# Graph message passing with a routed feed-forward block on one core: node sums and gates in two parts, and a shorter last block of sorted keys

## The chip, the core and the metric

The kernel runs on one core of one Trainium2 chip. A core has TensorE (matrix products into PSUM), VectorE, ScalarE, GpSimd and SyncE; transfers run on 16 DMA engines that are started from the queues of SyncE, ScalarE or GpSimd. The metric is the device time of one execution in microseconds, lower is better. All times inside the trace count from the start of the span.

## The reference

The input x has 6250 nodes with 256 features; `src` and `dst` are 200,000 edges. The result is computed in two residual steps:

```
x = x + segment_sum((layernorm(x) @ W.T + b)[dst], src)          # first step
xn = layernorm(x)
h  = xn @ W_gat;  a_src, a_dst = sums of h with att_src, att_dst per head (4 heads)
e  = leaky_relu(a_src[s] + a_dst[d]);  alpha = softmax of e over the edges of each d
agg = segment_sum(h[s] * alpha) + b_gat                          # 131072 edges and a loop per node
scores = layernorm(agg) averaged over heads  -> 4 experts, top 2, softmax over the two
x = x + sum over experts of gate[e] * (gelu(xn @ W1[e] + b1[e]) @ W2[e] + b2[e])
```

The change concerns the second step: the softmax sums per node, the gates, and the last sum over experts.

## The kernel before

Nodes are held in 49 tiles of 128 (`NB`); the last tile has 106 nodes (`TAIL`). The first 2300 us (the "common part") sort the edges, gather rows of `h_d` (line 649, 1564 gathers, GpSimd) and add them with matrix products.

Then the experts and the router run side by side. TensorE and ScalarE work through 12 chunks of four tiles (`NCH`) and four experts each; SyncE stores each expert's output to `y_d`. Meanwhile the sorted keys of the second edge list are worked off: 128 partitions with `TG` columns each. They are cut into 36 blocks (12 chunks times `GG` = 3) of `GW` = 30 columns. For each column GpSimd issues one indirect gather of 128 rows of the table (line 664, in `gather_block`). VectorE's `router_block` then runs scans over the block's columns (lines 1470 to 1501): it hands differences to ScalarE (`block_expo`), which answers with exponentials (line 843, inside `expert_chunk`, so ScalarE's expert work of the next expert stands behind it), and SyncE stores the block's running sums to `sums_d` (line 552). Expert 3 of the last chunk comes behind the exponentials of block 35.

After the last block GpSimd waits until the blocks are stored, and gathers for each of the 49 tiles the row of `sums_d` at which each node's run ends (line 678, 49 indirect gathers into `nsum`). At the same time VectorE, TensorE and ScalarE work out what is carried over from partition to partition (`tails`, lines 1514 to 1540, which ends with `m_carried`). VectorE then waits for all 49 gathers (line 1543) and works out the gates for all 49 tiles in about 87 small instructions over `[128, 49 x something]` (lines 1548 to 1605), with three short answers from ScalarE (lines 851, 853, 855).

Last comes `combine`, for each pair of tiles: eight instructions (line 1615) of 256 columns that multiply an expert's output with the gate and add it to `nodes`. The outputs of a pair (1 MB) are loaded from `y_d` into one of `FR` = 6 slots, which lie in the space of `weights` and `gathered` (line 565); the loop over 24 pairs goes in fours of six. When a pair is done SyncE stores it to `out` (line 570) and loads the pair six further on into its slot. `done` is a helper of VectorE: the instruction raises a semaphore and the next one waits for it.

Of the kernel before, what the change touches and what calls it, by code (L numbers as in the profile page):

```python
# [75 lines left out]
def gnn_ffn_kernel(nc, x, src, dst, gnn_W, gnn_b, W_gat, att_src, att_dst, b_gat, ln_gamma, ln_beta,  # L76
# [50 lines left out]
    TG = GW * GG * NCH  # L127
    BLOCK_WAITS = 9
    NS = FEAT + HEADS
# [3 lines left out]
    with ctx:  # L133
# [135 lines left out]
        edge_idx = sb("edge_idx", [P, TG], I32)  # L269
# [82 lines left out]
        spill_ready, spill_done, node_sums_in = s("spill_ready"), s("spill_done"), s("node_sums_in")  # L352
# [85 lines left out]
        def _(sp):  # L438
# [101 lines left out]
            def expert_outputs(i, start, tiles, next_start, blocks):  # L540

                for e in range(EXP):
                    if e == EXP - 1 and next_start is not None:
                        sp.wait_ge(up_done, (i + 1) * EXP * FC)
                        load_chunk(next_start, CHT)
                    sp.wait_ge(y_copied, EXP * i + e + 1)
                    sp.dma_start(y_d[bass.ds(start * P, tiles * P), e, :].rearrange("(n p) c -> p n c", p=P),
                                 yst[:, e % 2, 0:tiles, :]).then_inc(y_stored[e % 2], 16)
                    if blocks and e < GG:
                        k = (i - 1) * GG + e  # L550
                        sp.wait_ge(block_summed, k + 1)
                        sp.dma_start(sums_d.rearrange("(p t) f -> p t f", p=P)[:, bass.ds(k * GW, GW), :],
                                     edge_ring[:, e, :, :]).then_inc(block_stored[e], 16)
# [35 lines left out]
        def _(pool):  # L589
# [68 lines left out]
            def gather_block(i, g, first):  # L658
# [4 lines left out]
                for q in range(GW):  # L663
# [4 lines left out]
            for g in range(GG):  # L668
                gather_block(0, g, True)
# [7 lines left out]
            for n in range(NB):  # L677
                nc.gpsimd.indirect_dma_start(  # L678
                    nsum[:, n, :], None, sums_d[:, :],
                    bass.IndirectOffsetOnAxis(ap=end_idx[:, n:n + 1], axis=0)).then_inc(node_sums_in, 16)  # L680

        @block.scalar
        def _(act):
# [166 lines left out]
            act.wait_ge(share_expo, 1)  # L850
            nc.scalar.activation(shares, shares, ACT.Exp).then_inc(share_exp, 1)
            act.wait_ge(rvar_ready, 1)
            nc.scalar.activation(nv[1], nv[1], ACT.Sqrt).then_inc(rstd_in, 1)
            act.wait_ge(d_ready, 1)
            nc.scalar.activation(nv[13], nv[12], ACT.Exp).then_inc(dexp_ready, 1)
# [192 lines left out]
        def _(dve):  # L1048
# [265 lines left out]
            def route_flags():  # L1314
# [5 lines left out]
                done(V.tensor_scalar(edge_idx[:, :], key2[:, 0:TG], FIELD, None, ALU.bitwise_and))  # L1320
                V.tensor_copy(head_node[:, :], head_i[:, 1:3])
                V.tensor_scalar_min(head_i[:, 0:1], head_i[:, 0:1], N - 1)
                V.tensor_scalar_min(edge_idx[:, :], edge_idx[:, :], N - 1)
# [129 lines left out]
            over_heads = lambda a: a.unsqueeze(2).to_broadcast([P, GW, HEADS])  # L1453

            def router_block(i, g, more):

                k = i * GG + g
                waits = [0]
# [7 lines left out]
                rows = edge_ring[:, g, :, :]  # L1466
                dve.wait_ge(gat_in[g], (i + 1) * (16 * GW))
                if more:
                    V.tensor_copy(gat_slot[:, g, :], edge_idx[:, bass.ds((k + GG) * GW, GW)]).then_inc(slot_ready, 1)  # L1469
                V.tensor_copy(b_first, starts[:, bass.ds(k * GW, GW)])  # L1470
                V.tensor_scalar(b_reset, starts[:, bass.ds(k * GW, GW)], NEG, None, ALU.mult)
                after(V.tensor_copy(b_in, inside[:, bass.ds(k * GW, GW)]))

                after(V.tensor_tensor(rows[:, :, FEAT + HEADS:ROW], rows[:, :, FEAT + HEADS:ROW], over_heads(b_first), ALU.mult))
                for h in range(HEADS):
                    last = V.tensor_tensor_scan(e_blk[:, :, h], b_in, rows[:, :, FEAT + HEADS + h], carry_dst[:, h:h + 1], ALU.mult, ALU.add)
                after(last)
                after(V.tensor_copy(carry_dst, e_blk[:, GW - 1, :]))

                after(V.tensor_tensor(e_blk, e_blk, rows[:, :, FEAT:FEAT + HEADS], ALU.add))  # L1480
                after(V.scalar_tensor_tensor(out=e_blk, in0=e_blk, scalar=0.2, in1=e_blk, op0=ALU.mult, op1=ALU.max))
                for h in range(HEADS):
                    last = V.tensor_tensor_scan(m_run[:, 1:GW + 1, h], b_reset, e_blk[:, :, h], m_run[:, 0, h:h + 1], ALU.add, ALU.max)
                after(last)
                V.tensor_tensor(expo[:, :, 0:HEADS], e_blk, m_run[:, 1:GW + 1, :], ALU.subtract)
                V.tensor_tensor(expo[:, :, HEADS:2 * HEADS], m_run[:, 0:GW, :], m_run[:, 1:GW + 1, :], ALU.subtract).then_inc(block_expo, 1)
                dve.wait_ge(block_exp, k + 1)
                V.tensor_copy(rows[:, :, NS:ROW], m_run[:, 1:GW + 1, :])
                V.tensor_copy(m_run[:, 0, :], m_run[:, GW, :])
                for h in range(HEADS):  # L1490
                    V.tensor_tensor(rows[:, :, h * EXP:(h + 1) * EXP], rows[:, :, h * EXP:(h + 1) * EXP],
                                    expo[:, :, h].unsqueeze(2).to_broadcast([P, GW, EXP]), ALU.mult)
                V.tensor_copy(rows[:, :, FEAT:NS], expo[:, :, 0:HEADS])

                after(V.scalar_tensor_tensor(out=keep, in0=expo[:, :, HEADS:2 * HEADS], scalar=1.0, in1=over_heads(b_in),
                                             op0=ALU.min, op1=ALU.mult))
                for f in range(NS):
                    head = f // EXP if f < FEAT else f - FEAT
                    last = V.tensor_tensor_scan(rows[:, :, f], keep[:, :, head], rows[:, :, f], carry_sum[:, f:f + 1], ALU.mult, ALU.add)  # L1499
                after(last)  # L1500
                V.tensor_copy(carry_sum, rows[:, GW - 1, 0:NS]).then_inc(block_summed, 1)
# [7 lines left out]
            for g in range(GG):  # L1509
                router_block(NCH - 1, g, False)  # L1510
# [32 lines left out]
            dve.wait_ge(node_sums_in, 16 * NB)  # L1543
            n4 = lambda a: a.rearrange("p (n h e) -> p n h e", h=HEADS, e=EXP)
            n3 = lambda a: a.rearrange("p (n f) -> p n f", f=FEAT)
            over_n = lambda a: a.unsqueeze(1).to_broadcast([P, NB, FEAT])
            over_f = lambda a: a.unsqueeze(2).to_broadcast([P, NB, FEAT])
            done(V.tensor_tensor(m_node, nsum[:, :, NS:ROW], m_carried, ALU.max))
            V.tensor_tensor(shares[:, 0, :, :], nsum[:, :, NS:ROW], m_node, ALU.subtract)
            V.tensor_tensor(shares[:, 1, :, :], m_carried, m_node, ALU.subtract).then_inc(share_expo, 1)  # L1550
            dve.wait_ge(share_exp, 1)
            for part, val in enumerate((nsum, carried)):
                for h in range(HEADS):
                    V.tensor_tensor(val[:, :, h * EXP:(h + 1) * EXP], val[:, :, h * EXP:(h + 1) * EXP],
                                    shares[:, part, :, h].unsqueeze(2).to_broadcast([P, NB, EXP]), ALU.mult)
                last = V.tensor_tensor(val[:, :, FEAT:NS], val[:, :, FEAT:NS], shares[:, part, :, :], ALU.mult)
            done(last)
            done(V.tensor_tensor(nsum[:, :, 0:NS], nsum[:, :, 0:NS], carried[:, :, 0:NS], ALU.add))
            done(V.tensor_scalar_add(den, nsum[:, :, FEAT:NS], 1e-16))
            done(V.reciprocal(den, den))  # L1560
            for h in range(HEADS):
                last = V.tensor_tensor(n4(nw[0])[:, :, h, :], nsum[:, :, h * EXP:(h + 1) * EXP],
                                       den[:, :, h].unsqueeze(2).to_broadcast([P, NB, EXP]), ALU.mult)
            done(last)
            done(V.tensor_tensor(n3(nw[0]), n3(nw[0]), over_n(gpar[:, 0, :]), ALU.add))
            done(V.tensor_reduce(nv[0], n3(nw[0]), axis=AX.X, op=ALU.add))
            done(V.tensor_scalar(nv[0], nv[0], 1.0 / FEAT, None, ALU.mult))
            done(V.tensor_tensor(n3(nw[1]), n3(nw[0]), over_f(nv[0]), ALU.subtract))
            done(V.tensor_tensor(nw[2], nw[1], nw[1], ALU.mult))
            done(V.tensor_reduce(nv[1], n3(nw[2]), axis=AX.X, op=ALU.add))  # L1570
            V.tensor_scalar(nv[1], nv[1], 1.0 / FEAT, EPS, ALU.mult, ALU.add).then_inc(rvar_ready, 1)
            dve.wait_ge(rstd_in, 1)
            done(V.reciprocal(nv[2], nv[1]))
            done(V.tensor_tensor(n3(nw[1]), n3(nw[1]), over_f(nv[2]), ALU.mult))
            done(V.tensor_tensor(n3(nw[1]), n3(nw[1]), over_n(gpar[:, 1, :]), ALU.mult))
            done(V.tensor_tensor(n3(nw[1]), n3(nw[1]), over_n(gpar[:, 2, :]), ALU.add))
            for e in range(EXP):
                last = V.tensor_reduce(score[e], n4(nw[1])[:, :, :, e], axis=AX.X, op=ALU.add)
            done(last)
            for e in range(EXP):  # L1580
# [64 lines left out]
```

## Time and profile before

| | |
|---|---|
| median of 3 runs | 3856.17 us (3854.86 to 3868.43) |
| profiled execution, its own time | 3862.1 us |
| its span | 3860.3 us |
| TensorE busy | 2502.2 us (65%) |
| VectorE busy | 1902.9 us (49%) |
| ScalarE busy | 1212.0 us (31%) |
| GpSimd busy | 2744.4 us (71%) |
| mean granted TensorE clock | 0.813 |

The busy shares are averages over stages with different limits; what an edit is worth is read from the stage in which it lies. PEclk in a row is the clock granted to TensorE as a share of 2.4 GHz, so 0.50 is 1.2 GHz.

### The profile page before, as it was taken

The numbers are of one execution on the slowest core, as the hardware profiler recorded it, in microseconds if no ns is written. First come the engines' busy times: TensorE is split into PE (matmuls) and PEld (weight loads), VectorE is DVE, ScalarE is ACT, GpSimd is POOL, SyncE is SP. The second block draws the span as 40 slices with busy tenths as digits, with TensorE's granted clock in tenths as the row PEclk, the third lists the DMA queues.
The fourth block names the chain that finished last, engine by engine and source line by source line (L and its number), as shares of the span: only waits on it lengthen the run. The fifth ranks groups of instructions, "written<-read, shape, count | busy, mean of one in ns | idle before, by whom it ended". The sixth has DMA issues, their size and how long they took to land.

```text
span 3860.3 us, 48490 instructions
## 1 busy us (share of the span) xinstructions
PE 2502.2 (65%) x8325; PEld 1524.6 (39%) x8325; DVE 1902.9 (49%) x5189; ACT 1212.0 (31%) x3767; POOL 2744.4 (71%) x2767
## 2 busy tenths in 40 slices
PE   3767677676667666667776648776666767566720
PEld 2444444444444444444444425443333434333410
DVE  8767777875555555555555453323122222222139
ACT  4354444343333433343433303222122222212210
POOL 3467777777777777777777747777777777777740
PEclk8878888888887888887788778998888888888955
DMA  4133333344444444444444433222222222221226
GB/s 156 45 102 106 106 105 105 105 110 111 110 112 111 112 111 110 111 112 111 112 111 109 125 88 89 49 49 39 43 43 39 43 45 44 43 43 38 45 81 267
DMA packets 189927, 346.82 MB, mean 90 GB/s; under 512 B 56588, under 2 KB 122437, under 8 KB 189744
## 3 DMA queue, kind: packets, MB, share of 16 engines
q0 software_dynamic: 111232, 238.27, 26.1%
q1 hardware_dynamic: 77248, 105.31, 7.9%
q8 instruction: 76, 1.25, 0.1%
q10 hardware_dynamic: 1264, 1.11, 0.1%
q14 instruction: 107, 0.88, 0.1%
HBM read 284.26 MB, written 60.26 MB: 89 GB/s over the span
## 4 chain that ended last, share of the span: by engine, by line
POOL 46%; DMA 22%; issue 19%; DVE 5%; SPq 4%; PE 3%; ACT 1%; DVEq 0%; POOLq 0%; ACTq 0%
POOL big L664 26%; DMA gathered<-h_d,big 22%; POOL gathered L649 18%; SPq L495 4%; POOL big L678 1%; PE ps L898 1%; DVE big L1615 1%; PE ps L977 1%; ACT junk L710 1%; DVE big L1091 0%; DVE big L1081 0%; DVE big L1092 0%; DVE big L1082 0%; PE ps L887 0%; DVE stats L1239 0%
## 5 line engine op out<-in xcount | busy, mean ns | idle before, releaser
L649 POOL DMA_INDIRECT gathered<-h_d,big x1564 | 1587.0, 1015 | 488.6 <-issue 325.0
L977 PE MATMUL ps<-gathered,mid 128*128 x3512 | 1330.8, 518 | 609.0 <-SPq L492 411.0
L664 POOL DMA_INDIRECT big<-tab_d,big x1080 | 1029.4, 953 | 329.3 <-issue 329.3
L977 PEld LDWEIGHTS ps<-gathered,mid 128*128 128x128 f32 x3512 | 752.7, 237 | 997.1 <-issue 857.9
L1350 DVE TENSOR_TENSOR big<-big,ps 128x280 f32 x878 | 389.3, 443 | 814.7 <-PE ps L977 804.5
L1015 PE MATMUL ps<-late,weights 128*128 128x512 f32 (+1 forms) x832 | 412.4, 647 | 402.3 <-ACT gathered L834 395.1
L791 ACT ACTIVATE oh_hi<-digit_axis,big 128x64 bf16<-128x64 f32 x1024 | 350.6, 342 | 679.1 <-PE ps L983 678.0
L1333 DVE SCALAR_TENSOR_TENSOR mid<-ps,big,step_rows 128x256 f32<-128x256 f32 x878 | 421.8, 481 | 14.9 <-DVE late L1199 0.5
L1024 PE MATMUL ps<-weights,gathered 128*128 128x256 f32 x1568 | 390.8, 392 | 39.2 <-ACT gathered L834 39.2
L1015 PEld LDWEIGHTS ps<-late,weights 128*128 128x128 f32 x832 | 167.4, 216 | 623.5 <-ACT gathered L834 425.5
L1469 DVE COPY big<-edge_idx 128x30 int32 x33 | 6.4, 195 | 814.7 <-DMA big<-tab_d,big 814.7
L792 ACT ACTIVATE oh_lo<-digit_axis,big 128x128 bf16<-128x128 f32 x1024 | 398.1, 389 | 0.0
L1024 PEld LDWEIGHTS ps<-weights,gathered 128*128 128x128 f32 x1568 | 281.7, 189 | 158.6 <-ACT gathered L834 80.4
L839 ACT ACTIVATE mid<-ps 128x1024 f32<-128x1024 f32 (+1 forms) x52 | 50.7, 975 | 509.7 <-PE ps L1025 509.7
L786 ACT ACTIVATE step_rows<-big 128x2 f32 x878 | 168.4, 194 | 116.0 <-issue 52.4
L1081 DVE TENSOR_TENSOR big<-big 128x576 f32<-128x576 f32 (+1 forms) x301 | 200.0, 664 | 3.5 <-ACT big L691 0.5
L1082 DVE TENSOR_TENSOR big<-big 128x576 f32<-128x576 f32 (+1 forms) x301 | 197.8, 657 | 0.0
L834 ACT ACTIVATE gathered<-ps,b1s 128x512 f32<-128x512 f32 (+1 forms) x208 | 134.0, 662 | 198.6 <-PE ps L1015 197.7
L983 PE MATMUL ps<-oh_hi,oh_lo 128*128 128x64 bf16 x1024 | 174.8, 210 | 0.0
L983 PEld LDWEIGHTS ps<-oh_hi,oh_lo 128*128 128x128 bf16 x1024 | 116.1, 113 | 101.9 <-issue 22.8
L693 ACT ACTIVATE big<-ps 128x512 f32<-128x512 f32 x45 | 26.9, 599 | 402.5 <-PE ps L920 225.6
L1499 DVE TENSOR_TENSOR_SCAN big<-big 128x30 f32<-128x30 f32 x720 | 149.8, 289 | 1.3
(287 smaller groups left out, 1760.9 us busy)
## 6 DMA issues: line engine op xcount, KB each, us to landing
gathered<-h_d,big POOLq DMA_INDIRECT x1564, 2.8
y_d<-mid SPq DMA_DIRECT2D x48, 512.0 KB, 3.0
big<-tab_d,big POOLq DMA_INDIRECT x1080, 2.4
weights<-y_d SPq DMA_DIRECT2D x16, 1024.0 KB, 8.0
sums_d<-big SPq DMA_DIRECT2D x36, 360.0 KB, 2.4
gathered<-y_d SPq DMA_DIRECT2D x8, 1024.0 KB, 8.2
h_d<-gathered SPq DMA_DIRECT2D x25, 280.0 KB, 2.3
xT_d<-gathered SPq DMA_DIRECT2D x25, 256.0 KB, 2.1
```

Source lines behind the costliest of these rows:

```text
L649: nc.gpsimd.indirect_dma_start(gathered[:, n % RING, t, :], None, h_d[:, :], bass.IndirectOffsetOnAxis(ap=tile_cols[c][:, at:at + 1], axis ...
L664: nc.gpsimd.indirect_dma_start(edge_ring[:, g, q, :], None, tab_d[:, :], bass.IndirectOffsetOnAxis(ap=gat_slot[:, g, q:q + 1], axis=0)).th ...
L791: nc.scalar.activation(oh_hi[:, q % HQ, :], digit_axis[:, 0:64], ACT.Sign, bias=dig_hi[:, q:q + 1])
L792: nc.scalar.activation(oh_lo[:, q % HQ, :], digit_axis[:, :], ACT.Sign, bias=dig_lo[:, q:q + 1]).then_inc(digit_ready, 1)
L977: last = nc.tensor.matmul(ps_step[k % PRING], onehot[:, k % RING, t, :], flat[:, bass.ds(slot + t * DX, DX)], start=(t == 0), stop=(t == W ...
L983: nc.tensor.matmul(ps_hist, oh_lo[:, q % HQ, :], oh_hi[:, q % HQ, :], start=False, stop=False).then_inc(digit_done, 1)
L1015: last = nc.tensor.matmul(bank(f % 2)[:, 0:T], w1s[:, e, k, f * P:(f + 1) * P], xc[:, 0:tiles, k * P:(k + 1) * P], start=(k == 0), stop=(k ...
L1024: nc.tensor.matmul(y, hidden[:, e % 2, f, n * P:(n + 1) * P], w2s[:, e, f, :], start=(f == 0), stop=False)
L1081: V.tensor_tensor(tlo, lo, hi, ALU.min)
L1082: done(V.tensor_tensor(thi, lo, hi, ALU.max))
L1333: V.scalar_tensor_tensor(out=onehot[:, k % RING, :, :], in0=ps_iota.unsqueeze(1).to_broadcast([P, WIN, P]), scalar=block_base[:, k:k + 1], ...
L1350: V.tensor_tensor(nodes[:, bass.ds(col, DX)], nodes[:, bass.ds(col, DX)], ps_step[k % PRING], ALU.add).then_inc(step_added, 1)
```

## The change

The keys fill 1073 columns of each partition exactly (131072 edges and 49 x 128 marks, over 128). `TG` is now 1073 and not 36 x 30 = 1080, and the last block has 23 columns (`LAST_W`). The last turn of GpSimd's loop over chunks is written out, because its last block has another width. `edge_idx` keeps its size, and its unused columns are set to 0.

The node sums are gathered under two semaphores, the first for tiles 0 to 15 and the second for tiles 16 to 48. The gates become a function `gates(m)` that is called for each part and works on that part's slices. Between the two calls the first six pairs (tiles 0 to 11) are combined, written out and not in the loop. ScalarE's three answers are given twice.

```
-    TG = GW * GG * NCH
+    TG = (E2 + P * MARKS) // P
+    LAST_W = TG - GW * (GG * NCH - 1)
+    block_width = lambda i, g: LAST_W if i == NCH - 1 and g == GG - 1 else GW
+    NODE_PARTS = (0, 16, NB)
...
-                for q in range(GW):
+                for q in range(width):
...
-            with pool.Fori(1, NCH) as i:
+            with pool.Fori(1, NCH - 1) as i:
                 for g in range(GG):
-                    gather_block(i, g, False)
+                    gather_block(i, g, GW, False)
+            for g in range(GG):
+                gather_block(NCH - 1, g, block_width(NCH - 1, g), False)
...
-            for n in range(NB):
-                nc.gpsimd.indirect_dma_start(
-                    nsum[:, n, :], None, sums_d[:, :],
-                    bass.IndirectOffsetOnAxis(ap=end_idx[:, n:n + 1], axis=0)).then_inc(node_sums_in, 16)
+            for m in range(2):
+                for n in range(NODE_PARTS[m], NODE_PARTS[m + 1]):
+                    nc.gpsimd.indirect_dma_start(
+                        nsum[:, n, :], None, sums_d[:, :],
+                        bass.IndirectOffsetOnAxis(ap=end_idx[:, n:n + 1], axis=0)).then_inc(node_sums_in[m], 16)
...
-            act.wait_ge(share_expo, 1)
-            nc.scalar.activation(shares, shares, ACT.Exp).then_inc(share_exp, 1)
...
+            for m in range(2):
+                part = slice(NODE_PARTS[m], NODE_PARTS[m + 1])
+                act.wait_ge(share_expo, m + 1)
+                nc.scalar.activation(shares[:, :, part, :], shares[:, :, part, :], ACT.Exp).then_inc(share_exp, 1)
...
-            dve.wait_ge(node_sums_in, 16 * NB)
...
+            def gates(m):
+                part = slice(NODE_PARTS[m], NODE_PARTS[m + 1])
+                count = NODE_PARTS[m + 1] - NODE_PARTS[m]
...
+                dve.wait_ge(node_sums_in[m], 16 * count)
...
-            with dve.Fori(0, PAIRS // FR) as i:
+            assert 2 * FR <= NODE_PARTS[1]
+            gates(0)
+            for j in range(FR):
+                combine(j, j, 1, P, 2)
+            gates(1)
+            with dve.Fori(1, PAIRS // FR) as i:
                 for j in range(FR):
                     combine(i * FR + j, j, i + 1, P, 2)
             combine(PAIRS, 0, PAIRS // FR + 1, TAIL, 1)
```

The body of `gates(m)` is that of lines 1548 to 1605, on slices. `router_block` gets an argument `width` and works on `0:width` of its buffers; the store of a block takes `width` columns.

## Rows read from the trace of the kernel before

**Rows 1.** The page: busy time by engine, and the chain by line.
```profile
PE 2502.2 (65%) x8325; PEld 1524.6 (39%) x8325; DVE 1902.9 (49%) x5189; ACT 1212.0 (31%) x3767; POOL 2744.4 (71%) x2767
...
POOL big L664 26%; DMA gathered<-h_d,big 22%; POOL gathered L649 18%; SPq L495 4%; POOL big L678 1%; PE ps L898 1%; DVE big L1615 1%; PE ps L977 1%; ACT junk L710 1%; DVE big L1091 0%; DVE big L1081 0%; DVE big L1092 0%; DVE big L1082 0%; PE ps L887 0%; DVE stats L1239 0%
```

**Rows 2.** GpSimd's timeline: start us, us, engine, line, operation, [idle before, releaser].
```profile
3659.09 0.95 POOL L664 DMA_INDIRECT big<-tab_d,big  x1 [0.30 <-issue]
...
3667.85 0.95 POOL L664 DMA_INDIRECT big<-tab_d,big  x1 [0.30 <-issue]
3683.44 0.95 POOL L678 DMA_INDIRECT big<-sums_d,end_idx  x1 [14.64 <-DMA sums_d<-big]
...
3702.56 0.95 POOL L678 DMA_INDIRECT big<-sums_d,end_idx  x1 [0.30 <-issue]
...
3743.83 0.94 POOL L678 DMA_INDIRECT big<-sums_d,end_idx  x1 [0.30 <-issue]
```

**Rows 3.** VectorE's timeline from the last block to the pairs.
```profile
3694.64 0.68 DVE L1519 COPY step_iota<-ps 20x512 f32<-20x512 f32 x1 [13.84 <-PE ps L1034]
...
3706.59 0.36 DVE L1540 TENSOR_TENSOR big<-big 128x196 f32<-128x196 f32 x1
3746.27 0.36 DVE L1548 TENSOR_TENSOR big<-big 128x196 f32<-128x196 f32 x1 [39.31 <-DMA big<-sums_d,end_idx]
...
3777.49 12.76 DVE L1615 SCALAR_TENSOR_TENSOR big<-weights,big 128x256 f32 x32 [0.48 <-DVE big L1605]
...
3796.66 12.76 DVE L1615 SCALAR_TENSOR_TENSOR big<-weights,big 128x256 f32 x32
```

**Rows 4.** TensorE's timeline, expert 3 of the last chunk.
```profile
3676.52 6.50 PE L1015 MATMUL ps<-late,weights 128*128 128x512 f32 x8 [16.32 <-ACT gathered L834]
3683.81 1.99 PE L1024 MATMUL ps<-weights,gathered 128*128 128x256 f32 x8 [0.78 <-ACT gathered L834]
```

**Rows 5.** Two stretches by windows, TensorE alone: us, busy, PEclk, DMA share, GB/s.
```profile
3665.10:3682.20 17.10, 5.68 (x7) 0.50 0.10 25
3682.20:3699.30 17.10, 11.93 (x48) 1.00 0.20 40
```

**Rows 6.** SyncE's timeline, the first loads of y.
```profile
3698.18 2.29 SPq L565 DMA_DIRECT2D weights<-y_d  x4
```

**Rows 7.** Line 565 over the whole span, landing of its transfers.
```profile
DMA to landing us min/median/max: 5.6/8.1/16.0
```

**Rows 8.** VectorE's timeline, instructions of the gates.
```profile
3746.67 0.36 DVE L1549 TENSOR_TENSOR big<-big 128x196 f32<-128x196 f32 x1
3746.95 0.36 DVE L1550 TENSOR_TENSOR big<-big 128x196 f32<-128x196 f32 x1
...
3752.36 1.38 DVE L1560 RECIPROCAL big<-big 128x196 f32<-128x196 f32 x1
...
3755.00 0.97 DVE L1565 TENSOR_TENSOR big<-big,gpar 128x784 f32<-128x784 f32 x1
3756.01 0.97 DVE L1566 TENSOR_REDUCE big<-big 128x49 f32<-128x784 f32 x1
...
3771.14 0.21 DVE L1595 SCALAR_TENSOR_TENSOR big<-big 128x49 f32<-128x49 f32 x1
```

**Rows 9.** Landing of line 678's gathers: issued 3705 to 3712; all 49.
```profile
DMA to landing us min/median/max: 5.3/5.5/5.6
...
DMA to landing us min/median/max: 2.2/2.4/6.5
```

**Rows 10.** Two stretches of the common part, all engines.
```profile
700.00:750.00 50.00, 35.54 (x130) 22.93 (x129) 37.73 (x76) 19.95 (x81) 39.33 (x36) 0.81 0.39 104
2200.00:2250.00 50.00, 33.24 (x99) 19.94 (x100) 18.50 (x44) 4.87 (x24) 37.81 (x40) 0.83 0.44 115
```

**Rows 11.** A stretch of six pairs, all engines.
```profile
3815.80:3835.00 19.20, 0.00 (x0) 0.00 (x0) 19.11 (x49) 0.00 (x0) 0.00 (x0) 0.50 1.04 412
```

**Rows 12.** Line 649's gathers: duration ns min/median/max.
```profile
L649 POOL DMA_INDIRECT gathered<-h_d,big x1564: 945/949/1911, 208.8 to 2271.3; - x196
```

More of the change, by code:

```diff
@@ L1452, in _, with router_block @@
             done(V.tensor_copy(carry_dst, head_row[:, FEAT + HEADS:ROW]))
-            over_heads = lambda a: a.unsqueeze(2).to_broadcast([P, GW, HEADS])
-            def router_block(i, g, more):
+            def router_block(i, g, more, width=GW):
                 k = i * GG + g
+                over_heads = lambda a: a.unsqueeze(2).to_broadcast([P, width, HEADS])
+                first, reset, going = b_first[:, 0:width], b_reset[:, 0:width], b_in[:, 0:width]
+                scores, exps, kept = e_blk[:, 0:width, :], expo[:, 0:width, :], keep[:, 0:width, :]
                 waits = [0]
@@ L1464, in after @@
                     dve.wait_ge(block_steps, k * BLOCK_WAITS + waits[0])
[L1466 to L1467 removed]
+                rows = edge_ring[:, g, 0:width, :]
+                dve.wait_ge(gat_in[g], i * (16 * GW) + 16 * width)
                 if more:
                     V.tensor_copy(gat_slot[:, g, :], edge_idx[:, bass.ds((k + GG) * GW, GW)]).then_inc(slot_ready, 1)
[L1470 removed]
@@ L1471, in router_block @@
-                V.tensor_scalar(b_reset, starts[:, bass.ds(k * GW, GW)], NEG, None, ALU.mult)
-                after(V.tensor_copy(b_in, inside[:, bass.ds(k * GW, GW)]))
-                after(V.tensor_tensor(rows[:, :, FEAT + HEADS:ROW], rows[:, :, FEAT + HEADS:ROW], over_heads(b_first), ALU.mult))
+                V.tensor_copy(first, starts[:, bass.ds(k * GW, width)])
+                V.tensor_scalar(reset, starts[:, bass.ds(k * GW, width)], NEG, None, ALU.mult)
+                after(V.tensor_copy(going, inside[:, bass.ds(k * GW, width)]))
@@ L1475, in router_block @@
+                after(V.tensor_tensor(rows[:, :, FEAT + HEADS:ROW], rows[:, :, FEAT + HEADS:ROW], over_heads(first), ALU.mult))
                 for h in range(HEADS):
-                    last = V.tensor_tensor_scan(e_blk[:, :, h], b_in, rows[:, :, FEAT + HEADS + h], carry_dst[:, h:h + 1], ALU.mult, ALU.add)
+                    last = V.tensor_tensor_scan(scores[:, :, h], going, rows[:, :, FEAT + HEADS + h], carry_dst[:, h:h + 1], ALU.mult, ALU.add)
                 after(last)
-                after(V.tensor_copy(carry_dst, e_blk[:, GW - 1, :]))
@@ L1480, in router_block @@
-                after(V.tensor_tensor(e_blk, e_blk, rows[:, :, FEAT:FEAT + HEADS], ALU.add))
-                after(V.scalar_tensor_tensor(out=e_blk, in0=e_blk, scalar=0.2, in1=e_blk, op0=ALU.mult, op1=ALU.max))
+                after(V.tensor_copy(carry_dst, scores[:, width - 1, :]))
+                after(V.tensor_tensor(scores, scores, rows[:, :, FEAT:FEAT + HEADS], ALU.add))
+                after(V.scalar_tensor_tensor(out=scores, in0=scores, scalar=0.2, in1=scores, op0=ALU.mult, op1=ALU.max))
@@ L1491, in router_block @@
                     V.tensor_tensor(rows[:, :, h * EXP:(h + 1) * EXP], rows[:, :, h * EXP:(h + 1) * EXP],
-                                    expo[:, :, h].unsqueeze(2).to_broadcast([P, GW, EXP]), ALU.mult)
-                V.tensor_copy(rows[:, :, FEAT:NS], expo[:, :, 0:HEADS])
-                after(V.scalar_tensor_tensor(out=keep, in0=expo[:, :, HEADS:2 * HEADS], scalar=1.0, in1=over_heads(b_in),
+                                    exps[:, :, h].unsqueeze(2).to_broadcast([P, width, EXP]), ALU.mult)
@@ L1496, in router_block @@
+                V.tensor_copy(rows[:, :, FEAT:NS], exps[:, :, 0:HEADS])
+                after(V.scalar_tensor_tensor(out=kept, in0=exps[:, :, HEADS:2 * HEADS], scalar=1.0, in1=over_heads(going),
                                              op0=ALU.min, op1=ALU.mult))
@@ L1498, in router_block @@
                     head = f // EXP if f < FEAT else f - FEAT
-                    last = V.tensor_tensor_scan(rows[:, :, f], keep[:, :, head], rows[:, :, f], carry_sum[:, f:f + 1], ALU.mult, ALU.add)
+                    last = V.tensor_tensor_scan(rows[:, :, f], kept[:, :, head], rows[:, :, f], carry_sum[:, f:f + 1], ALU.mult, ALU.add)
                 after(last)
-                V.tensor_copy(carry_sum, rows[:, GW - 1, 0:NS]).then_inc(block_summed, 1)
+                V.tensor_copy(carry_sum, rows[:, width - 1, 0:NS]).then_inc(block_summed, 1)
                 assert waits[0] == BLOCK_WAITS
@@ L1557, in _ @@
[L1557 to L1580, printed above, removed]
-                V.tensor_scalar(score[e], score[e], 1.0 / HEADS, None, ALU.mult)
-                last = V.memset(rank[e], float(EXP - 1 - e))
```

138 lines of the change are left out of this document (86 added, 52 removed).

## The prediction, made before the changed kernel ran

> **What bounds the kernel now.** I read the page first [rows 1]. GpSimd is the busiest engine with 71% of the span, TensorE has 65%, and in the chain that ended last the gathers of L664 hold 26% and those of L649 18%. These shares say where the core spends its time, not where this edit works: the edit touches only what happens after the expert stage, so I went on to the timelines of GpSimd, VectorE and SyncE there.
>
> GpSimd [rows 2]: the last block of 30 gathers ends with the issue at 3667.85; the block's sums are stored, and at 3683.44 the first of 49 node-sum gathers goes out. The 16th starts at 3702.56, the 49th at 3743.83. One start to the next takes 1.25 us (60.39 us for 48), 0.95 of it busy and 0.30 issue. So this is a stretch whose length is a number of instructions.
>
> VectorE [rows 3]: L1519, the first step behind the last block that needs TensorE, starts at 3694.64; `m_carried` (L1540) is ready at 3706.95; then VectorE is idle 39.3 us until the last node sum has landed, 2.44 us after its issue started. The gates run from 3746.27 to 3777.49 (31.2 us), the 24 pairs from 3777.49 without a gap at 19.17 us for six, and the span ends at 3860.3. The reader should see two things: VectorE's 39.3 us of idle time lie ahead of work of which a third needs only 16 of the 49 gathers, and behind 3743.83 everything is one chain on VectorE.
>
> **Step 1, last block 23 columns.** Seven gathers go: 7 x 1.2517 = 8.76 us. The block's VectorE part shrinks too: about 200 elements fewer before its exponentials and 320 after, at 1.04 ns (worked out in step 3), with a little on ScalarE: 0.25 us before, 0.6 in all; the block's stores and waits stay as they are. So the exponentials come 9.0 us earlier, and the first node-sum gather goes out at 3683.44 - 9.4 = 3674.1. The loop over i is one shorter and its last turn written out. I cost that at nothing: the unlooped gathers of L678 have the pitch of the looped ones of L664 [rows 2].
>
> **Step 2, what the earlier block does to the last expert.** Expert 3's GELU stands behind block 35's exponentials on ScalarE; TensorE waits 16.3 us for it and starts at 3676.52 [rows 4]. It would start at 3667.5. But the granted clock is 0.50 from 3665.1 to 3682.2 and 1.00 behind that [rows 5]; TensorE had been idle since 3660.2. Nothing differs between the kernels up to 3659, so I keep the low level (1.2 GHz) where it is. Before, 5.7 us of expert 3 ran in it, now 14.7 would. From TensorE's restart to the first down matmul took 7.3 us [rows 4], nearly all at the low level; I take 8.2, to 3675.7. The down part and the transposes of the tails took 10.8 us at 1.00 (3683.81 to L1519 at 3694.64); 6.5 us at 0.50 do 3.25 of it, the other 7.6 end at 3689.8. So L1519 and everything from it to `m_carried` shift by 4.85 us and not by 9.0: `m_carried` at 3702.1. Bounds: 9.0 if the clock is not low there, which would move nothing below, as step 4 shows. The loads of y, issued behind expert 3's store, shift likewise, from 3698.18 to 3693.3 [rows 6]; the longest landing of one was 16.0 us [rows 7], so all six are there by 3713.
>
> **Step 3, gates in two parts.** The 87 instructions of the gates are issued twice. A dependent one over 784 elements takes 1.01 us start to start, 0.97 of it busy; one over 49 is busy 0.21, so 0.245 with the same pause [rows 8]: 1.04 ns an element and 0.194 us fixed. The elements per tile, added up over the code, are 289 at that rate (shares 12, scaling 40, sum and denominator 24, division 16, mean and variance 82, normalising 48, scores 24, ranks 18, top two 11, weights 14) and 6 in reciprocals (1.38 us busy for 196, so 6.2 ns each): 0.338 us a tile, 16.6 us for 49. The fixed part is 31.2 - 16.6 = 14.6 us. Gates of 16 tiles: 20.1 us; gates of 33: 25.8 us. The extra 14.6 us is the price of the split; bounds 13 and 16.
>
> Gates 0 starts at the later of `m_carried` (3702.1) and the 16th gather: 3674.1 + 19.1 = 3693.2, just as the loads of y begin. Gathers issued under those loads took 5.5 us to land and not 2.4 [rows 9], so 3698.7 at the most. `m_carried` decides: gates 0 from 3702.1 to 3722.2. ScalarE's three answers are in the fixed part.
>
> Six pairs: 19.2 us in the loop [rows 3], to 3741.4. Unrolled they may be quicker: an instruction over 256 elements without a dependence would be 0.07 us (L1549 to L1550, 0.28 us for 196 [rows 8]) + 0.27 = 0.34 us against the 0.40 of the loop (19.17 / 48), 16.3 us and 3738.5. That is the early bound.
>
> **Step 4, the other 33 gathers.** Without disturbance the last starts at 3674.1 + 60.4 = 3734.5. Now VectorE works beside them. The nearest rows: of L649, 36 gathers in 700 to 750, VectorE busy 37.7 us, took 1.093 us each; in 2200 to 2250, VectorE busy 18.5, 0.945 [rows 10]. That is +0.15 us each. About 11 gathers fall under the six pairs: +1.6 us; under the small instructions of the gates, which leave pauses as VectorE's work in the second stretch does, I take nothing. Last start 3736.1. Each finished pair now triggers a store of 256 KB and a load of 1 MB, while the last gathers are in flight. Under such traffic the landing was 5.5 us: 3741.6. Bounds: 2.4 (no disturbance) and 6.5, the longest of the 49 [rows 9].
>
> The Trainium skill, "DMA: Bandwidth & Descriptors", section "Anatomy of one DMA", gives a gather's time as about 2.0 us plus bytes over 436e3, which for these 12 KB is 2.03 us. By that the last gather would land at 3738.2, and the pairs' end at 3741.4 would decide. The forecast would not change by more than 0.2 us; the trace shows both 2.4 and 5.5, and the loaded case is the one here.
>
> **Step 5, the end.** Gates 1 starts when both are there: 3741.6. Plus 25.8: 3767.4. Then what follows 3777.49 today, 82.8 us, less six pairs (19.2): 63.6. End 3831.0 against 3860.3: 29.3 us saved. The pairs keep their pace: in the steady part VectorE has no gap although the DMA engines move 412 GB/s at a share of 1.04 [rows 11], and all six slots are full when gates 1 ends, as they are at the start today.
>
> The profiled execution took 3862.1 us, 1.8 more than its span; with the saving 3832.8. It stands 5.9 us above the median of the runs, 3856.17 (3854.86 to 3868.43). For the median: 3856.2 - 29.3 = 3827. The same by another way: 9.4 for the columns, 19.2 for the pairs, 5.4 for the part of the gates that goes ahead, less 4.7 us because the last sum lands later than the columns alone would give (3741.6 and not 3746.27 - 9.4 = 3736.9): 29.3.
>
> **Rivals.** (a) The gathers land later still. The y loads themselves took 8.1 us in the median and up to 16.0 [rows 7]. If the last gather took 13 us under loads and stores, gates 1 starts at 3749, and the saving is 22 us: 3834. For it speaks the full DMA share of [rows 11]; against it that six gathers in the full flood of the first loads took 5.3 to 5.6 [rows 9].
>
> (b) Slower than before: GpSimd stands still while VectorE runs. 23 gathers are out by 3702.1; the 26 left would start only behind the pairs, at 3741.4; the last starts at 3772.9 and lands at 3775.3, and 25.8 + 63.6 give 3864.7, 4.4 us slower. It decides from 29.3 us of standstill, that is 1.13 us on each of 26 gathers. The trace speaks against it: the largest excess of any of the 1564 gathers of L649 is 1.91 - 0.95 = 0.96 us, and the mean in the busiest stretch 0.15 [rows 10, 12]. The Trainium skill, "GPSIMD Engine Reference", section "Key points", says that GpSimd shares its SBUF interfaces with VectorE and contends with instructions that have two SBUF inputs, which the pairs' instruction has. The trace agrees in kind with +0.15 us for a gather, not in the size that would turn the sign.
>
> (c) The common part drifts. Its 1564 gathers (L649) fill 2060 us [rows 12]; 20 ns on each is 31 us and eats the saving. The instructions there are the same, and the runs before differ by 13.6 us, so half of it is possible, all of it unlikely.
>
> (d) The split hides nothing (gates 0 late for a reason I don't see), and only the columns remain: 9 us less, minus up to 14.6 for the second set of fixed costs, about 3861 in the worst case and 3847 in the best. Against it: the 39.3 us of idle time.
>
> (e) Better: gathers undisturbed and pairs quicker, gates 1 at 3738: 33 us, 3823.
>
> **Chances.** Forecast (24 to 32 us saved) 0.66, (e) 0.12, (a) 0.11, (b) 0.02, (c) 0.06, (d) 0.03. Half a per cent is 19.3 us, about what a measurement of this kernel can tell from no change. The forecast, (e) and nine tenths of (a) are faster: 0.88; (c), (d) and the rest give 0.09 the same and 0.03 slower. The range: from (e) with the spread of the runs, 3817, to (a) with the same spread upwards, 3841.
>
> **What the profile after would show.** The first L678 near 3674 and the last near 3736, with a mean above 953 ns; gates 0 from about 3702 for 20 us; the pairs directly behind it; no gap or a short one before gates 1 at 3741 to 3742, ended by a gather; gates 1 of 25.8 us; L1519 only about 5 us earlier because of the low clock. I am wrong if gathers under the pairs grow by more than 0.3 us each or land after more than 8 us, if the fixed part of the gates is far from 14.6, or if the time up to 3659 moves by more than some us.

## The result, and the profile after

The changed kernel took 3839.53 us in the median of six runs (3836.16 to 3844.16), the kernel before 3855.52 us in six (3848.32 to 3868.43): ratio 0.9956, 95% interval 0.9945 to 0.9967. That is 16.0 us, 0.44% less, where 29.3 us were forecast. The profiled execution has a span of 3842.4 us.

Most of what was forecast can be found in the profile; one row can't. GpSimd's timeline first, the rows that answer to [rows 2]; the numbers are start and duration in us, then engine and line. Lines 669 and 686 are lines 664 and 678 of before.

```profile
3658.42 0.95 POOL L669 DMA_INDIRECT big<-tab_d,big  x1 [0.30 <-issue]
3674.60 0.95 POOL L686 DMA_INDIRECT big<-sums_d,end_idx  x1 [15.23 <-issue]
...
3694.06 0.95 POOL L686 DMA_INDIRECT big<-sums_d,end_idx  x1 [0.30 <-issue]
...
3719.66 1.22 POOL L686 DMA_INDIRECT big<-sums_d,end_idx  x1 [0.31 <-issue]
3721.18 0.94 POOL L686 DMA_INDIRECT big<-sums_d,end_idx  x1 [0.30 <-issue]
3722.43 1.22 POOL L686 DMA_INDIRECT big<-sums_d,end_idx  x1 [0.30 <-issue]
3723.95 15.13 POOL L686 DMA_INDIRECT big<-sums_d,end_idx  x1 [0.30 <-issue]
3739.39 0.94 POOL L686 DMA_INDIRECT big<-sums_d,end_idx  x1 [0.30 <-issue]
...
3750.64 0.95 POOL L686 DMA_INDIRECT big<-sums_d,end_idx  x1 [0.30 <-issue]
```

One gather took 15.13 us, where its neighbours take 0.95. VectorE's timeline, which answers to [rows 3], shows what ran beside it (line 1633 is the pairs' instruction, line 1568 the first of each part of the gates):

```profile
3684.92 0.68 DVE L1530 COPY step_iota<-ps 20x512 f32<-20x512 f32 x1 [14.29 <-PE ps L1044]
...
3699.68 0.23 DVE L1568 TENSOR_TENSOR big<-big 128x64 f32<-128x64 f32 x1 [2.47 <-DMA big<-sums_d,end_idx]
...
3719.18 12.76 DVE L1633 SCALAR_TENSOR_TENSOR big<-weights,big 128x256 f32<-128x256 f32 x32
3731.85 6.41 DVE L1633 SCALAR_TENSOR_TENSOR big<-gathered,big 128x256 f32<-128x256 f32 x16
3753.05 0.30 DVE L1568 TENSOR_TENSOR big<-big 128x132 f32<-128x132 f32 x1 [14.78 <-DMA big<-sums_d,end_idx]
...
3778.65 12.76 DVE L1633 SCALAR_TENSOR_TENSOR big<-weights,big 128x256 f32 x32 [0.48 <-DVE big L1624]
```

The pairs run from 3719.18 to 3738.26 without a pause. The gather that started in their midst ends at 3739.08, 0.82 us behind them; ten follow at the usual pitch, the last of them starts at 3750.64 and lands 2.4 us later, and VectorE has waited 14.8 us. The end is as far behind gates 1 as forecast (25.6 us of gates, 63.7 behind them). So the shortfall in the profile (an end of 3842.4 where 3831.0 was forecast) lies between 3724 and 3753: the last gather starts 14.5 us later than forecast and lands 3.1 us quicker (2.4 and not 5.5), together 11.4. Two stretches by windows, all engines:

```profile
3724.00:3738.30 14.30, 0.00 (x0) 0.00 (x0) 14.27 (x37) 0.00 (x0) 14.30 (x1) 0.50 0.98 342
3738.30:3745.00 6.70, 0.00 (x0) 0.00 (x0) 0.00 (x0) 0.00 (x0) 5.18 (x6) 0.50 1.03 400
```

In the first, VectorE runs 37 instructions and GpSimd one. In the second the DMA engines are as full as in the first (share 1.03, 400 GB/s), VectorE is idle, and GpSimd issues at its usual pitch.

### The profile page after: what moved, and what is told of

Same layout as the page of the kernel before. It is cut to its first block, busy times and chain, and to the rows that moved or that the text cites. A ratio compares the mean times of both kernels' runs of the same rounds, so it can differ in the third digit from the quotient of the medians.

```text
span 3842.4 us, 48472 instructions
## 1 busy us (share of the span) xinstructions
PE 2499.5 (65%) x8325; PEld 1522.1 (40%) x8325; DVE 1916.8 (50%) x5277; ACT 1217.5 (32%) x3772; POOL 2754.3 (72%) x2760
## 4 chain that ended last, share of the span: by engine, by line
POOL 46%; DMA 23%; issue 19%; DVE 4%; SPq 4%; PE 3%; ACT 1%; DVEq 0%; POOLq 0%; ACTq 0%
POOL big L669 26%; DMA gathered<-h_d,big 23%; POOL gathered L654 18%; SPq L499 4%; POOL big L686 2%; PE ps L908 1%; ACT junk L718 1%; DVE big L1633 1%; PE ps L987 1%; DVE big L1091 0%; DVE big L1101 0%; DVE big L1092 0%; DVE big L1102 0%; PE ps L897 0%; DVE stats L1129 0%
## 5 line engine op out<-in xcount | busy, mean ns | idle before, releaser
L1344 DVE SCALAR_TENSOR_TENSOR mid<-ps,big,step_rows 128x256 f32<-128x256 f32 x878 | 421.8, 481 | 14.8 <-PE ps L987 0.5
L1510 DVE TENSOR_TENSOR_SCAN big<-big 128x30 f32<-128x30 f32 (+1 forms) x720 | 149.7, 289 | 1.3
```

The lines of the kernel that those rows point to most:

```text
L1344: V.scalar_tensor_tensor(out=onehot[:, k % RING, :, :], in0=ps_iota.unsqueeze(1).to_broadcast([P, WIN, P]), scalar=block_base[:, k:k + 1], ...
```

## The experiments

Two theories. **A**: VectorE's unbroken stream of instructions holds GpSimd's gather. **B**: the stores and reloads of finished pairs, which begin at 3722.7, hold it.

All profiles in one table. To be free of the drift of the common part, times are counted from the start of the first node-sum gather, taken from each GpSimd timeline; "end" is the span less that start. Where no gather is held under the pairs, the longest is mostly the one beside an outer product of VectorE (line 1542), which the section on the prediction takes up.

| kernel | first node sum | longest gather | pairs end | gates 1 starts | end |
|---|---|---|---|---|---|
| before | 3683.4 | 1.2 | | 62.8 (all gates) | 176.9 |
| changed | 3674.6 | 15.1 | 63.7 | 78.5 | 167.8 |
| changed again | 3667.3 | 15.5 | 63.5 | 78.2 | 167.6 |
| no traffic | 3664.4 | 15.5 | 63.6 | 78.3 | 175.3 |
| operand in PSUM | 3667.0 | 1.7 | 63.6 | 67.0 | 156.4 |
| wait for each | 3666.2 | 1.4 | 69.8 | 69.7 | 159.0 |
| pause each pair | 3667.0 | 1.3 | 63.9 | 67.4 | 156.7 |
| pause each pair, again | 3666.2 | 2.0 | 64.8 | 68.2 | 157.6 |
| one pause | 3674.7 | 6.4 | 65.3 | 75.1 | 164.6 |
| columns alone | 3671.0 | 1.9 | | 63.4 (all gates) | 177.5 |
| split alone | 3668.8 | 1.2 | | 63.0 | 171.4 |
| pause, late traffic | 3670.3 | 1.7 | 64.7 | 65.0 | 154.3 |
| plain addition | 3664.9 | 1.9 | 60.9 | 68.3 | 157.5 |
| constant factor | 3666.6 | 1.2 | 60.3 | 67.3 | 156.6 |

**1. No traffic during the pairs.**

```
             for j in range(FR):
                 load_final(j, j)
+            sp.wait_ge(d_ready, 2)
```

> SyncE issues no store of a finished pair and no reload of a slot until the differences of the second part of the gates are ready, so the DMA engines carry only the node-sum gathers while VectorE combines the first six pairs; VectorE's stream stays as it is. Theory A (VectorE's stream of instructions with two SBUF inputs and no pause between them holds GpSimd): one gather of about 15 us again, ended within 1 us of the last instruction of the sixth pair, gates 1 at about 3753. Theory B (the stores and reloads hold the gather): no gather above 2 us, the last gather starts at about 3737, gates 1 at 3739 to 3740. The total is no test here, since pairs 6 to 11 then wait for their loads: some 8 to 12 us more at the end by either theory.

The hold is there, with nothing on the DMA engines. GpSimd's and VectorE's timelines, and the stretch by windows:

```profile
3713.29 15.53 POOL L687 DMA_INDIRECT big<-sums_d,end_idx  x1 [0.30 <-issue]
```
```profile
3708.91 12.76 DVE L1634 SCALAR_TENSOR_TENSOR big<-weights,big 128x256 f32<-128x256 f32 x32
3721.59 6.42 DVE L1634 SCALAR_TENSOR_TENSOR big<-gathered,big 128x256 f32<-128x256 f32 x16
```
```profile
3713.20:3728.00 14.80, 0.00 (x0) 0.00 (x0) 14.80 (x38) 0.00 (x0) 14.71 (x1) 0.50 0.01 1
```

It ends at 3728.82, 0.81 us behind the pairs. B has fallen. (The end is 7.5 us later, expected 8 to 12, because pair 6 and the last tile now wait for their loads.)

**2. One SBUF tensor less.** The first operand is read from PSUM.

```
-  in0=fin_slot[j][0:rows, t, e, :]
+  in0=bank(2)[0:rows, 0:D] if early else fin_slot[j][0:rows, t, e, :]
```

`early` is true for the first six pairs, here and below.

> The first six pairs' instructions read their first operand from PSUM in place of the loaded expert outputs, so these twelve tiles leave the experts' sum out; the count of instructions, their width, the waits, the stores and the reloads stay. One SBUF input is left per instruction. Theory A in its narrow form (two SBUF inputs are what holds GpSimd): no gather above 1.3 us, last gather at 3736, gates 1 at 3739 to 3742, total 11 to 14 us less than the changed kernel. Theory A in its wide form (any unbroken stream of VectorE): a hold of 15 us as before. Theory B (traffic): a hold of 15 us as before.

VectorE's stream is as dense as before (48 instructions in 18.89 us) and still takes its factor from SBUF, yet every gather beside it takes 0.94 us:

```profile
3711.74 18.89 DVE L1633 SCALAR_TENSOR_TENSOR big<-ps,big 128x256 f32<-128x256 f32 x48
```
```profile
3712.21 0.94 POOL L686 DMA_INDIRECT big<-sums_d,end_idx  x1 [0.30 <-issue]
...
3724.71 0.94 POOL L686 DMA_INDIRECT big<-sums_d,end_idx  x1 [0.30 <-issue]
```

The end is 11.4 us nearer. It is not the stream as such that holds, but a stream with two tensors in SBUF. This is one profile.

**3. A wait before each instruction.**

```
+  at = (q * EXP + e) * 2 + t if early else 0
+  if early and at:
+      dve.wait_ge(fin_step, at)
```

> In the first six pairs each instruction waits until the one before has finished, so they no longer overlap: about 0.51 us a piece and not 0.396, 24.7 us for the 48 and not 19.1. Theory A: GpSimd gets in between, gathers under the pairs take 1.0 to 1.5 us and none above 2.5; the last lands at 3739 to 3745, the pairs end at 3744, gates 1 at 3744 to 3746, total 7 to 9 us below the changed kernel (3831 to 3833 by its median). Theory B: the hold stays, about 15 to 20 us, gates 1 at 3753 to 3758, total 0 to 5 us above the changed kernel.

No hold; the gathers under the pairs take 0.94 to 1.15 us. The pairs last 25.4 us. Median 3825.74 us (four runs), ratio to before 0.9930 (0.9914 to 0.9947); the end is 8.8 us nearer than in the changed kernel, where 7 to 9 were expected.

**4. A pause only ahead of each pair.** As 3, with `at % 8 == 0`.

> In the first six pairs only the first instruction of each pair waits for the one before: a pause after every eighth. Theory A: a hold ends at such a pause, so holds of at most 3.2 us; if every gather is held once, one gather gets out per pair, five or six under the pairs, and 5 to 7 are left behind them, gates 1 at 3745 to 3750. If a pause of 0.04 us is too short for GpSimd, a hold of 15 us as before. Theory B: a hold of 15 us as before.

I had expected single holds of up to 3.2 us. There are none: ten of the fourteen gathers beside the pairs take at most 1.07 us, and the longest takes 1.28.

```profile
3715.27 1.07 POOL L686 DMA_INDIRECT big<-sums_d,end_idx  x1 [0.30 <-issue]
3716.64 1.28 POOL L686 DMA_INDIRECT big<-sums_d,end_idx  x1 [0.30 <-issue]
3718.23 1.07 POOL L686 DMA_INDIRECT big<-sums_d,end_idx  x1 [0.30 <-issue]
3719.61 0.95 POOL L686 DMA_INDIRECT big<-sums_d,end_idx  x1 [0.30 <-issue]
```

The pairs cost 20.0 us and not 19.1. A break in the stream every 3.3 us is enough.

**5. One single pause**, ahead of the 25th instruction (`at == 24`).

> One single wait for the instruction before, ahead of the 25th of the 48 instructions of the first six pairs. Theory A: the hold ends at that pause and another begins in the second half: two holds, each ended within 1 us of a break of the stream; the first at most 9.5 us, ended 9.6 to 10.5 us behind the first pair's start, then one to four gathers out, then a second hold to the end of the pairs of 4 to 8 us. A hold that ignores the pause and lasts 15 us speaks against A.

Two holds with two gathers between them, GpSimd's timeline:

```profile
3722.41 1.21 POOL L686 DMA_INDIRECT big<-sums_d,end_idx  x1 [0.30 <-issue]
3723.93 1.28 POOL L686 DMA_INDIRECT big<-sums_d,end_idx  x1 [0.30 <-issue]
3725.51 5.63 POOL L686 DMA_INDIRECT big<-sums_d,end_idx  x1 [0.30 <-issue]
3731.45 1.07 POOL L686 DMA_INDIRECT big<-sums_d,end_idx  x1 [0.31 <-issue]
3732.83 1.28 POOL L686 DMA_INDIRECT big<-sums_d,end_idx  x1 [0.30 <-issue]
3734.41 6.42 POOL L686 DMA_INDIRECT big<-sums_d,end_idx  x1 [0.30 <-issue]
3741.14 0.94 POOL L686 DMA_INDIRECT big<-sums_d,end_idx  x1 [0.30 <-issue]
```

The pairs start at 3720.68, so the first hold ends 10.5 us into them, as forecast for a pause after 24 of 48. In each half the hold begins 4.8 us or less behind the start, and the gathers before it pass. Why the first ones pass and a later one doesn't, no run here shows. This too is one profile.

**6. The columns alone**, and **7. the split alone**: the two edits without the pairs between.

```
-    NODE_PARTS = (0, 16, NB)
+    NODE_PARTS = (0, NB)            # and one part in all three loops
```
```
             gates(0)
-            for j in range(FR):
-                combine(j, j, 1, P, 2)
             gates(1)
-            with dve.Fori(1, PAIRS // FR) as i:
+            with dve.Fori(0, PAIRS // FR) as i:
```

> The last block has 23 columns, the node sums and the gates stay in one part, and all 24 pairs come behind them. By the terms of the prediction: 9.4 us below the kernel before, ratio 0.9976; GpSimd's first node-sum gather 9 us earlier, the gates 31.2 us from the landing of the last gather, no gather held, since VectorE runs no pairs beside GpSimd. If the common part drifts by itself between builds, the difference can be anything from 3 to 16 us; the difference counted from the first node-sum gather to the end must then still be 176.9 us, as before.

> Both parts of the gates, but no pair between them: the second part follows when the last gather has landed, then all 24 pairs in the loop. Theory A: no long stream beside GpSimd, so no gather above 2 us; gates 1 starts 63 us behind the first node-sum gather (78.5 in the changed kernel), takes 25.6 us, and the end is 5.5 us nearer to that gather than with one part: 171.4 us behind it. Against the changed kernel (167.8 us behind it) 3.6 us longer: of the 19 us that the six pairs bring, the hold took 15.5. Theory B expects the same here, since the traffic too only begins behind gates 1; the run measures the terms.

Ratios 0.9979 (0.9969 to 0.9988) and 0.9959 (0.9946 to 0.9972); the ends are 177.5 and 171.4 us behind the first node sum. So the split of the gates brings 6.1 us in the profile, by the terms 5.4, and the columns 0.2%, by the terms 0.24%. (The columns alone were expected to end at 176.9, as before; the 0.6 us more lie in the gathers, one of which took 1.85 us.) The split alone measures the same as the whole change (0.9956): the pairs between the parts brought 3.6 us of their 19, in the profile, and nothing that the runs can tell.

**8. The pause, and the traffic held back** until the last node sum has landed.

```
+            sp.wait_ge(node_sums_in[1], 16 * (NB - NODE_PARTS[1]))   # ahead of the stores
```

> A pause after every eighth instruction of the first six pairs, and SyncE starts the stores and reloads of finished pairs only when all node sums have landed. No hold, and the last gathers land 2.4 us and not 5 to 5.5 us behind their issue: gates 1 starts 57 us behind the first node-sum gather at about the end of the pairs (59.7 us in the kernel with the pauses alone), 2 to 3 us saved more, so about 3822 to 3823 where the pauses alone gave 3825.4. The six stores and reloads then lie under gates 1 (7.9 MB, about 19 us, gates 1 takes 25.6), and pair 6 doesn't wait. If they do not fit, a wait for y shows ahead of pair 6 and the gain is gone.

The last gather lands 2.4 us behind its issue, when the pairs end. VectorE's timeline:

```profile
3714.91 13.33 DVE L1637 SCALAR_TENSOR_TENSOR big<-weights,big 128x256 f32<-128x256 f32 x32
3728.35 6.61 DVE L1637 SCALAR_TENSOR_TENSOR big<-gathered,big 128x256 f32<-128x256 f32 x16
3735.27 0.30 DVE L1569 TENSOR_TENSOR big<-big 128x132 f32<-128x132 f32 x1 [0.31 <-DMA big<-sums_d,end_idx]
```

VectorE waits 0.31 us. The end is at 154.3, 2.4 and 3.3 us nearer than in the two profiles with the pauses alone. Median 3825.31 us (five runs) against 3860.11 for the kernel before, measured beside it: ratio 0.9911 (0.9897 to 0.9924), the lowest of all. The 57 and 59.7 us of the expectation were both about 8 us too small (65.0 and 67.4 measured); only their difference was near, 2.7 against 2.4.

**9. The pause timed, and the changed kernel again**, both on one chip.

> The kernel with a pause after every eighth instruction of the first six pairs, now timed. One look gave 3825.4 us and 156.7 us from the first node-sum gather to the end. By theory A it stands 11 us below the changed kernel in the same call, and 2.3 us above the kernel that also holds the traffic back: ratio to the kernel before 0.992 to 0.993.

> The changed kernel once more, unaltered, to compare with the paused one on one chip and to see whether the hold is there in a second profile: one gather of 15 us, begun 49 us behind the first node-sum gather and ended within 1 us of the sixth pair's end; ratio 0.9956 as before.

Pause: 3825.64 us, ratio 0.9931 (0.9918 to 0.9945). Changed kernel: 3834.70 us, ratio 0.9954 (0.9941 to 0.9968), with the hold in its profile too:

```profile
3716.09 15.53 POOL L686 DMA_INDIRECT big<-sums_d,end_idx  x1 [0.30 <-issue]
```

Five runs each, 9.1 us apart by the medians (11 expected), 10.0 in the profiles counted from the first node sum (157.6 and 167.6). No gather under the paused pairs took more than 1.28 us. By the ratios the intervals of 8 and of the pause alone overlap, so that the late traffic adds to the pause is shown in the profile only.

**10. A plain addition, and 11. a constant factor.** In the first six pairs either the instruction or its factor is another.

```
-  V.scalar_tensor_tensor(out=x1, in0=fin, scalar=gate[...], in1=x1, op0=ALU.mult, op1=ALU.add)
+  V.tensor_tensor(x1, fin, x1, ALU.add)                                       # 10
+  V.scalar_tensor_tensor(out=x1, in0=fin, scalar=0.5, in1=x1, ...)            # 11
```

> In the first six pairs the instruction with a factor and a sum is replaced by a plain addition of two SBUF tensors of the same width (the gate is left out for these twelve tiles); the waits stay. If any unbroken stream with two SBUF inputs holds GpSimd: one gather held from the fourth onwards to the end of the pairs, 10 to 15 us. If it is this instruction's slower pace (0.396 us for 256 columns where 0.34 is expected of the addition) that keeps the port taken: no hold or single gathers of at most 2 us, gates 1 at 64 to 67 us behind the first node-sum gather.

> The first six pairs keep the instruction with factor and sum and both SBUF tensors, but the factor is the constant 0.5 and no longer a column of the gates (so these twelve tiles are summed with a wrong factor). If the read of the factor from SBUF takes part in the hold: no gather above 2 us, gates 1 at 65 to 69 us behind the first node-sum gather, end at 156 to 158. If it is the instruction with its two SBUF tensors alone, at its pace of 0.396 us for 256 columns: one gather held 15 us to the end of the pairs, gates 1 at 78, end at 167.6. A pace of 0.34 us would tell that the factor costs the 0.06 us.

Neither has a long hold, though both read two SBUF tensors without a pause. The plain addition, VectorE and then one gather of GpSimd:

```profile
3709.61 10.83 DVE L1634 TENSOR_TENSOR big<-weights,big 128x256 f32<-128x256 f32 x32
```
```profile
3715.51 1.04 POOL L686 DMA_INDIRECT big<-sums_d,end_idx  x1 [0.30 <-issue]
```

The constant factor, VectorE and then GpSimd:

```profile
3710.66 10.82 DVE L1633 SCALAR_TENSOR_TENSOR big<-weights,big 128x256 f32<-128x256 f32 x32
3721.40 5.46 DVE L1633 SCALAR_TENSOR_TENSOR big<-gathered,big 128x256 f32<-128x256 f32 x16
```
```profile
3713.55 1.04 POOL L686 DMA_INDIRECT big<-sums_d,end_idx  x1 [0.31 <-issue]
3714.90 1.03 POOL L686 DMA_INDIRECT big<-sums_d,end_idx  x1 [0.30 <-issue]
...
3725.63 1.03 POOL L686 DMA_INDIRECT big<-sums_d,end_idx  x1 [0.30 <-issue]
3726.97 0.94 POOL L686 DMA_INDIRECT big<-sums_d,end_idx  x1 [0.30 <-issue]
```

The same instruction on the same two tensors now starts every 0.336 us (32 of them from 3710.66 to 3721.40) where it started every 0.396 with the factor from SBUF, and a gather beside it takes 1.04 us, 0.1 more than usual. So in these runs the long hold came only with three things at once: two tensors in SBUF (2), a factor read from SBUF (10, 11), and no break for some microseconds (3, 4, 5). Whether it is the read of the factor or the slower pace that comes with it, experiments 10 and 11 don't part; the slow pace alone is not enough, since the stream of experiment 2 was as slow and held nothing. Experiments 10 and 11 are one profile each.

## Why the prediction was right or wrong

**The step that failed is step 4**: "That is +0.15 us each. About 11 gathers fall under the six pairs: +1.6 us." Measured: 4 gathers went out under the pairs, one of them held to their end, and the last started at 3750.64 and not at 3736.1. Rival (b), GpSimd standing still while VectorE runs, was the right mechanism in part: it stood still under the pairs (15.1 us), not under the gates, and so cost half of the 29.3 us from which it would have decided. It had a chance of 2 in 100, and was argued away with the largest excess of 1564 gathers. Those ran beside other instructions: sort steps (lines 1081, 1082, 1091 and 1092; two SBUF tensors, no factor) and line 1333, whose first operand lies in PSUM. By experiment 2 the second kind holds nothing. A sort step does hold a gather, but only to its own end, and the gather is done 0.82 us behind it. VectorE and GpSimd of before:

```profile
779.46 0.75 DVE L1082 TENSOR_TENSOR big<-big 128x576 f32<-128x576 f32 x1
779.50 1.53 POOL L649 DMA_INDIRECT gathered<-h_d,big  x1 [0.31 <-SPq L497]
```

So an excess of this kind says how long the instruction beside the gather is, not what a stream of other instructions does. The instruction of the pairs had never run beside GpSimd in the kernel before.

There was a row of the right kind that I had in the timeline and did not read: the outer product for the carried sums (line 1531, line 1542 of the changed kernel; two SBUF tensors and a factor from SBUF) stretched the gather that began under it. VectorE and GpSimd before, then the changed kernel:

```profile
3698.68 1.50 DVE L1531 SCALAR_TENSOR_TENSOR big<-iota_c,head_node,big 128x1225 f32<-128x1225 f32 x1
3698.50 0.94 POOL L678 DMA_INDIRECT big<-sums_d,end_idx  x1 [0.30 <-issue]
3699.75 1.24 POOL L678 DMA_INDIRECT big<-sums_d,end_idx  x1 [0.30 <-issue]
```
```profile
3688.95 1.50 DVE L1542 SCALAR_TENSOR_TENSOR big<-iota_c,head_node,big 128x1225 f32<-128x1225 f32 x1
3689.61 1.65 POOL L686 DMA_INDIRECT big<-sums_d,end_idx  x1 [0.30 <-issue]
```

Before, VectorE's instruction covered only the first 0.43 us of the second gather; in the changed kernel it covered 0.84. Both gathers end 0.81 us behind the end of the outer product, and so does the gather caught by it in every one of the fourteen profiles (0.81 to 0.82 us), the same distance at which the 15 us holds came free. A gather that had begun before the outer product, as the one at 3698.50, was not stretched. That is a standstill until VectorE's instruction is done and not a slower pace, and it would have made (b) a serious case for the 19 us of pairs.

The Trainium skill has a rule of this shape, "SBUF — State Buffer", section "SBUF: two separate sides": the port pair that VectorE and GpSimd share is locked exclusively, for VectorE's instructions with two SBUF inputs against a GpSimd operation that reads SBUF; whichever starts first has it for its whole instruction, and the other is blocked. The trace agrees for single instructions: the outer product and the sort step each held a gather to their own end. It differs for the pairs: there the hold went on through some 38 instructions, and single gathers passed the same stream for its first 4.8 us. A stream of plain additions with two SBUF tensors cost a gather only 0.1 us.

The other steps:

- Step 1, the columns: first node sum forecast 9.4 us earlier. The columns alone ended by 0.21% earlier in the runs (0.12 to 0.31), forecast 0.24. In the profile of the change the first node sum came 8.8 us earlier, 1.8 of which the common part had already brought (the first table gather started at 2308.59 and not 2310.43). GpSimd took 2.4 us from the landing of the last block's store to its next gather where it took 0.9 before, in the changed kernel and in the columns alone. Both have the written-out loop turn, which I had costed at nothing; that it is the cause is likely and not shown.
- Step 2, the clock: wrong, without effect. The low stretch ended with 10.2 us and not 17.1, after TensorE had resumed at 3666.87; windows, TensorE alone:

```profile
3662.20:3672.40 10.20, 5.53 (x7) 0.50 0.08 29
3672.40:3689.50 17.10, 12.00 (x48) 1.00 0.18 39
```

  So L1519's successor started at 3684.92, 9.7 us earlier and not 5, and `m_carried` was ready at 3697.2. Gates 0 was then decided by the 16th gather: started at 3694.06, landed 5.6 us later under the loads of y. It began at 3699.68, forecast 3702.1.
- Step 3, the gates: 19.5 us (forecast 20.1) and 25.6 us (25.8). The two parts together take 13.9 us more than the 31.2 in one, forecast 14.6 with bounds of 13 and 16.
- The early bound of the pairs (16.3 us unrolled) was wrong: the pace stayed at 0.398 us. The loop was not what set it; the factor is (0.336 us without).
- Landing under traffic, 5.5 us: right where it could be seen. In the kernel with pauses the last gather starts at 61.8 and gates 1 at 67.4, 5.6 us later; with the traffic held back it is 2.4. In the changed kernel itself it was 2.4, because the hold had pushed the last gather behind the traffic (DMA share 0.20 from 3745 to 3753).
- Step 5: 63.7 us behind gates 1 (63.6).

Counted from the first node sum, the forecast was 3831.0 - 3674.1 = 156.9 us to the end. The changed kernel has 167.8; the same kernel with a pause each pair has 156.7 and 157.6. The sum was right for that kernel, which has the overlap that step 4 assumed; what it lacked for the changed one is the hold.

The forecast of 3827 us stands against 3839.5 measured; the saving was 16.0 us and not 24 to 32. That the range of 3817 to 3841 held the result, near its upper end, is luck: that end was drawn from rival (a), later landings, which did not come, and not from the standstill that did. "Within 0.5%", where the result lies, had been given 9 in 100.

## What to carry to other kernels

When work of one engine is put beside another's for the first time, look in the trace for the same instruction, operand for operand, beside it; if there is none, price the overlap from zero to a full standstill, and give that a real chance. Of a stretched row, read what its end coincides with, and not only how much longer it is. A gather on GpSimd next to a long unbroken run of VectorE instructions with two SBUF tensors and a factor from SBUF can be shut out for as long as the run lasts; a wait of VectorE for its own last result every few microseconds cost 0.9 us here, and the kernel was 9 us faster for it. And when two transfers compete, hold back the one that has time: the stores and reloads waited under the gates at no cost.

## What the runs showed of the hardware

- One gather was held 15.1 to 15.5 us by 48 instructions in 19.1 us, in three profiles of three, and came free 0.8 us behind them. With a break every 3.3 us the longest took 1.3, in three profiles of three.
- A gather that began under a single instruction of VectorE with two SBUF tensors (1.50 us long, with a factor from SBUF) was done 0.81 to 0.82 us behind the end of that instruction, in fourteen profiles of fourteen; beside a plain sort step of 0.75 us it was 0.82 in the row shown.
- The same instruction over 256 columns started every 0.396 us with its factor from SBUF and two SBUF tensors, every 0.336 with a constant; a plain addition every 0.335.
- A gather of 128 rows of 96 bytes landed 2.4 us behind its issue alone, and 5.5 to 5.6 us under the traffic of the pairs or of the first loads of y.
